# Four chained cross-attention layers on one core: layer 3's row maximum subtracted by VectorE, with new step orders, fewer waits and lighter VectorE steps

## The chip, the core and the metric

The kernel runs on one core of a Trainium2 chip. Four compute engines work side by side, each through its own list of instructions in order: TensorE (PE in the profile; its weight loads are PEld), VectorE (DVE), ScalarE (ACT) and GpSimd (POOL); SyncE (SP) starts the DMAs. They are tied together by semaphores alone. The metric is the device time of one execution in microseconds; the time before is 1492.05 us, the median of 3 runs.

## The reference

128 sequences of 64 tokens with 128 features pass through four layers, each with a context of the same size. Cut to what matters:

```python
x = L0(x, ctx)   # 16 heads of 8, masked softmax attention, layer norm, relu FFN, layer norm
x = L1(x, ctx)   # 16 heads of 8, softmax attention, gelu FFN
x = L2(x, ctx)   # pooled context, agreement softmax over tokens, sigmoid gate, layer norm
# L3: 16 heads of 64
normed = x * rsqrt(mean(x ** 2) + eps) * norm_w
scores = einsum('bhqd,bhkd->bhqk', split(normed @ wq), split(ctx @ wk))
attn = softmax(scores)
x = x + merge(einsum('bhqk,bhkd->bhqd', attn, split(ctx @ wv))) @ wo

# L2's agreement, one number for each token
agreement = sum(text_proj * vision_proj, axis=-1)
```

## The kernel before

The 128 sequences are cut into 16 groups of 8 (512 tokens). A group's work is cut into named steps, and each engine runs its steps of all groups in one written order: `PLANS` holds for each engine a list of `step@number`, the step of group g is placed at `TURN * g + number`, and `program()` sorts by that. Only the order that comes out matters; nothing waits for the numbers. So the engines work on three groups at once: while a group is in layer 3, the next one (marked ') is in layer 1 and the one after (marked '') in layer 0. What one engine does between one S3(0) and the next is called a turn here.

The steps that the text speaks of, with layers 0 and 1 as l, halves u, tiles t:

- `q`, `k`, `v` (PE): projections; `qm`, `km`, `vm` take them from PSUM to SBUF, masked by head (ScalarE, VectorE, VectorE).
- `S` (PE): scores of a half into four banks; `max` (DVE): the negated row maximum `negmax`, in bf16; `shift` (PE): one bf16 product of an identity with `negmax`, which adds it to the bank; `exp` (ACT): bank to `prob`; `sum` (DVE): row sums and their reciprocal; `norm` (POOL): `prob` times the reciprocal; `PT` (PE): transposes; `probT` (ACT); `O` (PE): 64x32 products with `Vm`; `ctx` (DVE); `o` (PE): output projection.
- Layer 3 has the same chain in four parts m = 0 to 3 with banks e = 0, 1 and halves h: `S3`, `max3`, `shift3`, `exp3` (two ACTIVATEs of 256 columns for each bank), `sum3`, `norm3`, `PT3`, `prob3T`, `O3`, `ctx3`, `out3`. `rows` (PE) and `rms_rows` (DVE) give the scale that `exp3` needs.
- Layer 2: `agree` (DVE) multiplies the text by a vector for each sequence, `ag` (PE) sums it over features by a product with a matrix of ones, `amax`, `route`, `gate_pre` follow.

The eight PSUM banks are given out by a table (`BANKS`); a step that takes a bank waits until the last holder has been read (`EMPTIED_BY`). The bank of `S3` is free after `exp3`. The places in the code: `S3` waits for every K3 and Q3 step by itself, 16 waits for m = 0:

```python
for p in range(PAIRS):
    if m == 0:
        pe.wait_ge(*k3_ready(g, p))
        pe.wait_ge(*q3_ready(g, p))
```

## Time and profile before

| | |
|---|---|
| median of 3 runs (lowest, highest) | 1492.05 us (1490.93, 1493.82) |
| the profiled execution | 1493.37 us, of which the span of instructions is 1491.8 us |
| busy in the span | PE 1399.8, DVE 1074.7, ACT 955.0, POOL 504.2 us |
| mean granted TensorE clock | 0.993 of full |

Busy time counts an instruction from its start to its end. Matmuls overlap, so a busy TensorE is not one at its limit: how long a step holds the engine is read from the start of the next step. In the rows a f32 product of `order` counts as two matmul records in the profile.

### The profile page before, as it was taken

Reading aid. Unit: us, or ns where it says so; the run is one execution under the profiler, and the core shown is the slowest. Engines: PE = TensorE matmul, PEld = TensorE weight load, DVE = VectorE, ACT = ScalarE, POOL = GpSimd, SP = SyncE. Lnnn points to the kernel's source line nnn. Section 1 sums busy time; section 2 is a strip of 40 time slices with the busy share of each in tenths; the row PEclk is TensorE's granted clock in tenths of the full one; section 3 lists DMA queues with packets and bytes.
Section 4 is the critical chain, followed back from the end, with each engine's and each line's share of the span. In section 5 each row is a group of like instructions: output and inputs, shape, how many; then the busy total and the mean of one; then the engine's idle time right before and its main releaser. Section 6 shows DMA issues by size and latency. Waiting matters only on the chain.

```text
span 1491.8 us, 48987 instructions
## 1 busy us (share of the span) xinstructions
PE 1399.8 (94%) x20359; PEld 1031.9 (69%) x20359; DVE 1074.7 (72%) x2647; ACT 955.0 (64%) x1879; POOL 504.2 (34%) x539
## 2 busy tenths in 40 slices
PE   5689999999999999999999999999999999999887
PEld 4356767767676676767767776776767767686666
DVE  6467778676776867778676777867678686776743
ACT  4365657576666756767576676757667676666645
POOL 3141524224251332514224251432425233251412
PEclk9899999999999999999999999999999999999999
DMA  4000000000000000000000000000000000000000
GB/s 144 15 2 2 17 9 17 9 16 10 2 17 9 17 9 2 17 9 17 9 16 10 1 18 8 17 9 8 18 1 17 9 16 10 1 10 2 2 9 9
DMA packets 27799, 20.03 MB, mean 13 GB/s; under 512 B 1088, under 2 KB 27200, under 8 KB 27328
## 3 DMA queue, kind: packets, MB, share of 16 engines
q1 hardware_dynamic: 27584, 16.90, 3.9%
q8 instruction: 167, 2.74, 0.8%
q14 instruction: 48, 0.39, 0.1%
HBM read 12.70 MB, written 4.19 MB: 11 GB/s over the span
## 4 chain that ended last, share of the span: by engine, by line
PE 79%; ACT 7%; DVE 6%; POOL 4%; issue 4%; DMA 0%; SPq 0%; POOLq 0%; DVEq 0%; ACTq 0%
PE bank L751 65%; PE bank L760 14%; ACT V L1114 2%; POOL prob L1202 2%; ACT prob L1132 2%; POOL prob L1182 1%; ACT K L1109 1%; DVE sums L1465 1%; DVE negmax L1311 1%; DVE z L1376 1%; POOL rstd L1189 0%; ACT probT L1064 0%; ACT room L1091 0%; DVE stats L1361 0%; DVE sums L1316 0%
## 5 line engine op out<-in xcount | busy, mean ns | idle before, releaser
L1182 POOL TENSOR_TENSOR prob<-prob,rinv 128x512 f32<-128x512 f32 x256 | 262.0, 1047 | 357.3 <-DVE rinv L1318 357.1
L760 PE MATMUL bank<-cst,prob 128*128 128x128 f32 x1536 | 213.7, 277 | 15.1 <-POOL prob L1182 7.1
L760 PEld LDWEIGHTS bank<-cst,prob 128*128 128x128 f32 x1536 | 174.3, 141 | 66.3 <-issue 37.5
L1202 POOL TENSOR_TENSOR prob<-prob,rinv 128x512 f32<-128x512 f32 x128 | 132.0, 1042 | 199.5 <-DVE rinv L1469 199.5
L1311 DVE TENSOR_REDUCE negmax<-bank 128x8 bf16<-128x512 f32 x256 | 161.3, 681 | 41.8 <-PE bank L751 41.1
L1064 ACT ACTIVATE probT<-bank 128x512 f32<-128x512 f32 x256 | 138.5, 599 | 75.0 <-PE bank L760 74.7
L1057 ACT ACTIVATE prob<-bank 128x512 f32<-128x512 f32 x256 | 141.0, 612 | 70.1 <-PE bank L751 70.0
L1316 DVE TENSOR_REDUCE sums<-prob 128x8 f32<-128x512 f32 x256 | 167.3, 653 | 17.8 <-ACT prob L1057 16.9
L1186 POOL TENSOR_TENSOR var_eps<-mv,ln_eps 128x4 f32<-128x4 f32 x48 | 15.1, 314 | 384.3 <-DVE mv L1366 384.3
L1132 ACT ACTIVATE prob<-bank,rms_rows 128x256 f32<-128x256 f32 x256 | 102.7, 481 | 46.4 <-PE bank L751 46.4
L751 PE MATMUL bank<-negmax,ident_b 128*128 128x512 bf16 x384 | 124.3, 383 | 6.4 <-DVE negmax L1311 5.1
L751 PE MATMUL bank<-wt,Q 128*128 128x128 f32 x1024 | 126.1, 277 | 0.1
L751 PEld LDWEIGHTS bank<-wt,Q 128*128 128x128 f32 x1024 | 121.5, 192 | 6.1 <-issue 1.3
L751 PE MATMUL bank<-room,wt 128*128 128x512 f32 x256 | 124.0, 599 | 0.0
L1459 DVE TENSOR_REDUCE negmax<-bank 128x8 bf16<-128x512 f32 x128 | 81.6, 669 | 38.7 <-PE bank L751 38.6
L1145 ACT ACTIVATE Q<-bank 128x512 f32<-128x512 f32 x128 | 75.1, 605 | 50.9 <-PE bank L751 50.2
L1114 ACT ACTIVATE V<-bank 128x512 f32<-128x512 f32 x128 | 70.6, 606 | 39.1 <-PE bank L751 38.9
L1140 ACT ACTIVATE prob3T<-bank 128x512 f32<-128x512 f32 x128 | 73.0, 613 | 30.8 <-PE bank L760 29.4
L1109 ACT ACTIVATE K<-bank 128x512 f32<-128x512 f32 x128 | 74.5, 618 | 28.1 <-PE bank L751 28.0
L1465 DVE TENSOR_REDUCE sums<-prob 128x8 f32<-128x512 f32 x128 | 84.6, 661 | 10.8 <-ACT prob L1132 10.5
L1330 DVE TENSOR_SCALAR half_ctx<-bank,cst,vec 128x126 f32<-128x126 f32 (+1 forms) x128 | 46.1, 401 | 60.5 <-PE bank L751 60.5
L751 PE MATMUL bank<-prob3T,V 64*64 64x64 f32 x4096 | 77.7, 221 | 12.7 <-issue 11.5
(168 smaller groups left out, 2952.1 us busy)
## 6 DMA issues: line engine op xcount, KB each, us to landing
x_in<-in_x SPq DMA_DIRECT2D x16, 256.0 KB, 3.0
c_in<-in_ctx SPq DMA_DIRECT2D x16, 256.0 KB, 3.8
out<-y SPq DMA_DIRECT2D x16, 256.0 KB, 2.3
Q<-in_split_weights SPq DMA_DIRECT2D x1, 1536.0 KB, 8.4
wt<-in_weights SPq DMA_DIRECT2D x1, 1024.0 KB, 10.6
wt<-in_weights SPq DMA_DIRECT2D x1, 640.0 KB, 5.4
wt<-in_weights SPq DMA_DIRECT2D x4, 128.0 KB, 10.4
cst<-in_constants SPq DMA_DIRECT2D x1, 229.0 KB, 2.7
```

What stands on the lines that cost most here:

```text
L751: return nc.tensor.matmul(o, lhsT, rhs, start=start, stop=stop, skip_group_check=True)
L760: last = nc.tensor.transpose(o[:, k * P:(k + 1) * P], src(k), ident)
L1057: nc.scalar.activation(prob[l][:, t].rearrange("p c k -> p (c k)"), bank(g, "S", l, u, t)[:, :], ACT.Exp, scale=SCALE8).then_inc(exp_ready ...
L1064: nc.scalar.activation(probT[:, t].rearrange("p s q -> p (s q)"), bank(g, "PT", l, u, t)[:, :], ACT.Identity).then_inc(probT_ready.sem, 1)
L1109: nc.scalar.activation(K3[:, p].rearrange("p b k -> p (b k)"), bank(g, "k3", p)[:, :], ACT.Identity)\
L1114: nc.scalar.activation(V3[:, b // 2, b % 2].rearrange("p j d -> p (j d)"), bank(g, "v3", b)[:, :], ACT.Identity).then_inc(v3_ready.sem, 1)
L1132: last = nc.scalar.activation(prob3[:, m % 2, :, i, :].rearrange("p (t e) k -> p t e k", e=2)[:, :, e, :], bank(g, "S3", m, e)[:, 256 * i: ...
L1182: nc.gpsimd.tensor_tensor(pr, pr, ri, ALU.mult).then_inc(norm_ready.sem, 1)
L1202: nc.gpsimd.tensor_tensor(pr, pr, ri, ALU.mult).then_inc(norm3_ready.sem, 1)
L1311: nc.vector.tensor_reduce(negmax[l][:, t, :], bank(g, "S", l, u, t)[:, :].rearrange("p (c k) -> p c k", c=8), AX.X, ALU.max, negate=True). ...
L1316: nc.vector.tensor_reduce(sums[l][:, t, :], prob[l][:, t], AX.X, ALU.add).then_inc(sum_ready.sem, 1)
L1465: nc.vector.tensor_reduce(sums3[:, m % 2, 4 * h:4 * h + 4].rearrange("p j i -> p (j i)"), prob3[:, m % 2, 4 * h:4 * h + 4].rearrange("p j ...
```

## The change

- Layer 3: `shift3` leaves TensorE. A new VectorE step `sub3` reads the bank, adds `negmax3` (now f32) along each row and writes f32 to `prob3`; `exp3` then works in place on `prob3` in SBUF. The bank of `S3` is free after `sub3`.
- `km` moves from VectorE to ScalarE (two ACTIVATEs with scale and bias).
- `agree` is gone: `ag` is now eight f32 products of 64 columns, each with a column of `gv` repeated 128 times as the weights, where it was one of 512 columns with the ones.
- `vm` copies only the columns that the mask keeps (256 of 512 for each of two instructions); the rest of `Vm` is cleared once by GpSimd at the start.
- `O` waits for one `probT` signal instead of four; `S3(0)` for two signals instead of 16.
- All of `PLANS` and `BANKS` is new; `TURN` is the same.

```diff
@@ PLANS (one line of each engine's new list)
+            cT@0.7520 xT@2.1145 q.0@9.4806 k.0@9.7888 vis@11.1723 v.1@13.1118 v.0@13.1515 S.0.0@15.5739
...
-            "S3": lambda g, m, e: exp3_ready(g, m, e), "PT3": lambda g, m, h: prob3T_ready(g, m, h),
+            "S3": lambda g, m, e: shifted3(g, m, e), "PT3": lambda g, m, h: prob3T_ready(g, m, h),
...
-                    for t in range(QUAD):
-                        pe.wait_ge(*probT_ready(g, l, u, t))
+                    pe.wait_ge(*max((probT_ready(g, l, u, t) for t in range(QUAD)), key=lambda ready: ready[1]))
...
-                    pe.wait_ge(*agree_in_ready(g))
-                    mm(bank(g, "ag")[:, :], ones[:, :], agree_in).then_inc(ag_filled.sem, 1)
+                    pe.wait_ge(*ffn_ready(g, 1))
+                    pe.wait_ge(*gv_ready(g))
+                    for b in range(GB):
+                        rows = slice(b * L, b * L + L)
+                        last = mm(bank(g, "ag")[:, rows], gv[:, cg, 1, b:b + 1].broadcast_to([P, P]), x1T[1][:, rows],
+                                  start=(b == 0))
+                    last.then_inc(ag_filled.sem, 1)
...
-                    for p in range(PAIRS):
-                        if m == 0:
-                            pe.wait_ge(*k3_ready(g, p))
-                            pe.wait_ge(*q3_ready(g, p))
+                    if m == 0:
+                        pe.wait_ge(*k3_ready.whole(g))
+                        pe.wait_ge(*q3_ready.whole(g))
...
-                elif kind == "shift3":
-                    m, e = index
-                    pe.wait_ge(*max3_ready(g, m, e))
-                    mm(bank(g, "S3", m, e)[:, :], ident_b[:, :],
-                       negmax3[:, m % 2, e, :].unsqueeze(2).broadcast_to([P, 8, L]), start=False)\
-                        .then_inc(shifted3.sem, 1)
...
+                elif kind == "km":
...
+                    for k in range(2):
+                        last = nc.scalar.activation(Km[l][:, :, k, :], bank(g, "k", l)[:, :].rearrange("p (b k) -> p b k", b=GB),
+                                                    ACT.Identity, bias=bkm[:, l, k:k + 1], scale=m_c2[:, k:k + 1])
+                    last.then_inc(km_ready.sem, 1)
...
+                        own = prob3[:, m % 2, :, i, :].rearrange("p (t e) k -> p t e k", e=2)[:, :, e, :]
+                        last = nc.scalar.activation(own, own, ACT.Exp, scale=rms_rows[:, 2 * m + i:2 * m + i + 1])
...
+            pool.memset(Vm[:, :, :, :, :], 0.0).then_inc(vm_cleared, 1)
...
-                        last = nc.vector.tensor_tensor(Vm[:, :, 2 * u:2 * u + 2, k, :], both,
-                                                       m_vc[:, k, :].unsqueeze(1).unsqueeze(1).broadcast_to([P, 2, 2, P]),
-                                                       ALU.mult)
+                        own = Vm[:, :, k, 2 * u:2 * u + 2, :].rearrange("p l j (n c d) -> p l (j n) c d", c=2, d=8)
+                        last = nc.vector.tensor_copy(own[:, :, :, k, :], both[:, :, :, k, :])
...
-                elif kind == "agree":
...
+                elif kind == "sub3":
+                    m, e = index
+                    dve.wait_ge(*max3_ready(g, m, e))
+                    own = prob3[:, m % 2].rearrange("p (t e) i k -> p e i t k", e=2)[:, e]
+                    nc.vector.tensor_tensor(own, bank(g, "S3", m, e)[:, :].rearrange("p (i t k) -> p i t k", i=2, t=4),
+                                            negmax3[:, m % 2, e, :].rearrange("p (i t) -> p i t", i=2).unsqueeze(3)
+                                            .broadcast_to([P, 2, 4, L]), ALU.add).then_inc(shifted3.sem, 1)
```

Three places of the new order, in the turn that holds S3(0) of group 6. First TensorE from S3(0) (the first row with `K,Q`) on, before. `rms_own` is `rows`, the three rows with `c_high` and `c_low` are `k`, `negmax` rows are `shift` and `shift3`, `room` is S of layer 1, `prob` is PT3:

```order
L751 MATMUL bank<-rms_own,cst 128x8
L751 MATMUL bank<-K,Q 64x64 x32
L751 MATMUL bank<-c_high,w_high 128x512
L751 MATMUL bank<-c_low,w_high 128x512
L751 MATMUL bank<-c_high,w_low 128x512
L751 MATMUL bank<-negmax,ident_b 128x512 x5
L751 MATMUL bank<-K,Q 64x64 x32
L751 MATMUL bank<-negmax,ident_b 128x512
L751 MATMUL bank<-room 128x2x64 x16
L751 MATMUL bank<-negmax,ident_b 128x512
L760 MATMUL bank<-cst,prob 128x128 x4
```

The same place after the change:

```order
L769 MATMUL bank<-K,Q 64x64 x32
L769 MATMUL bank<-rms_own,cst 128x8
L769 MATMUL bank<-c_high,w_high 128x512
L769 MATMUL bank<-c_low,w_high 128x512
L769 MATMUL bank<-c_high,w_low 128x512
L769 MATMUL bank<-negmax,ident_b 128x512
L769 MATMUL bank<-K,Q 64x64 x32
L769 MATMUL bank<-negmax,ident_b 128x512 x2
L769 MATMUL bank<-room 128x2x64 x16
L778 MATMUL bank<-cst,prob 128x128 x8
L769 MATMUL bank<-K,Q 64x64 x32
```

The `shift3` products are gone, `rows` has moved behind S3(0), and both PT3 steps now stand directly behind S(1,0) of the next group.

Second, VectorE from the first `max3` of the group, before. L1311 is `max` of layers 0 and 1, L1459 `max3`, L1293 `km`, L1465 and L1469 `sum3`:

```order
L1455 COPY rms_rows<-bank 128x8
L1459 TENSOR_REDUCE negmax<-bank 128x8 x2
L1293 TENSOR_SCALAR room<-bank,vec,m_c 128x8x64 x2
L1465 TENSOR_REDUCE sums<-prob 128x8
L1469 RECIPROCAL rinv<-sums 128x8
L1459 TENSOR_REDUCE negmax<-bank 128x8
L1465 TENSOR_REDUCE sums<-prob 128x8
L1469 RECIPROCAL rinv<-sums 128x8
L1459 TENSOR_REDUCE negmax<-bank 128x8
L1311 TENSOR_REDUCE negmax<-bank 128x8 x3
```

The same place after the change, where L1470 is `max3`, L1476 `sub3`, L1483 and L1487 `sum3`:

```order
L1470 TENSOR_REDUCE negmax<-bank 128x8
L1466 COPY rms_rows<-bank 128x8
L1470 TENSOR_REDUCE negmax<-bank 128x8
L1476 TENSOR_TENSOR prob<-bank,negmax 128x2x4x64 x2
L1470 TENSOR_REDUCE negmax<-bank 128x8 x2
L1483 TENSOR_REDUCE sums<-prob 128x8
L1487 RECIPROCAL rinv<-sums 128x8
L1483 TENSOR_REDUCE sums<-prob 128x8
L1487 RECIPROCAL rinv<-sums 128x8
L1476 TENSOR_TENSOR prob<-bank,negmax 128x2x4x64 x2
L1329 TENSOR_REDUCE negmax<-bank 128x8 x3
```

Two `sub3` stand where `km` stood, all four `max3` of S3(0) and S3(1) come ahead of the first `sum3`, and the `sub3` of S3(1) come behind both `sum3` of S3(0).

Third, ScalarE ahead of the first `exp3` of the group (L1124 is Q3, L1071 ln_out, L1047 qm, L1132 `exp3`, L1057 `exp`), before:

```order
L1124 ACTIVATE Q<-bank 128x512 x6
L1071 ACTIVATE x2T<-bank,vec 128x512
L1124 ACTIVATE Q<-bank 128x512 x2
L1047 ACTIVATE room<-bank,bqm,cst 128x8x64 x2
L1132 ACTIVATE prob<-bank,rms_rows 128x4x64 x4
```

And after (L1151 Q3, L1098 ln_out, L1084 `exp`, L1063 qm, L1078 `km`, L1160 `exp3`):

```order
L1151 ACTIVATE Q<-bank 128x512 x6
L1098 ACTIVATE x2T<-bank,vec 128x512
L1151 ACTIVATE Q<-bank 128x512 x2
L1084 ACTIVATE prob<-bank 128x512
L1063 ACTIVATE room<-bank,bqm,cst 128x8x64 x2
L1078 ACTIVATE room<-bank,bkm,m_c 128x8x64 x2
L1160 ACTIVATE prob<-prob,rms_rows 128x4x64 x4
```

`km` of layer 1 and one `exp` of layer 0 now stand between qm and the first `exp3`.

## Rows read from the trace of the kernel before

**Rows 1.** The page's span and its busy time of each engine.
```profile
span 1491.8 us, 48987 instructions
PE 1399.8 (94%) x20359; PEld 1031.9 (69%) x20359; DVE 1074.7 (72%) x2647; ACT 955.0 (64%) x1879; POOL 504.2 (34%) x539
```
**Rows 2.** The page's chain that ended last, by engine.
```profile
PE 79%; ACT 7%; DVE 6%; POOL 4%; issue 4%; DMA 0%; SPq 0%; POOLq 0%; DVEq 0%; ACTq 0%
```
**Rows 3.** Timeline of TensorE (start, length): S3(0) of groups 2 and 13.
```profile
321.66 1.16 PE L751 MATMUL bank<-K,Q 64*64 64x64 f32 x64 [0.27 <-issue]
...
1299.36 1.04 PE L751 MATMUL bank<-K,Q 64*64 64x64 f32 x56 [0.25 <-issue]
```
**Rows 4.** Windows of a turn: start:end, length, busy PE, PEld, DVE, ACT, POOL; clock.
```profile
678.64:692.86 14.22, 12.35 (x322) 8.70 (x322) 12.18 (x24) 9.82 (x21) 5.35 (x5) 1.00 0.14 39
692.86:716.02 23.16, 22.84 (x534) 20.06 (x533) 17.48 (x43) 15.90 (x33) 16.14 (x16) 1.00 0.01 4
716.02:767.49 51.47, 51.04 (x421) 35.27 (x420) 37.18 (x97) 33.67 (x65) 9.66 (x12) 1.00 0.02 6
```
**Rows 5.** Timeline of TensorE in that turn, from S3(0) to S3(2).
```profile
678.64 1.16 PE L751 MATMUL bank<-K,Q 64*64 64x64 f32 x64 [0.25 <-issue]
...
686.49 0.63 PE L760 MATMUL bank<-cst,prob 128*128 128x128 f32 x4 [0.20 <-POOL prob L1202]
...
687.48 1.16 PE L751 MATMUL bank<-K,Q 64*64 64x64 f32 x64
```
**Rows 6.** Timeline of VectorE at the same place: two max3, km, one sum3.
```profile
679.82 1.29 DVE L1459 TENSOR_REDUCE negmax<-bank 128x8 bf16<-128x512 f32 x2 [1.23 <-PE bank L751]
681.03 1.52 DVE L1293 TENSOR_SCALAR room<-bank,vec,m_c 128x512 f32<-128x512 f32 x2
682.91 0.69 DVE L1465 TENSOR_REDUCE sums<-prob 128x8 f32<-128x512 f32 x1 [0.37 <-ACT prob L1132]
```
**Rows 7.** Timeline of ScalarE there: qm, then four exp3.
```profile
678.30 1.44 ACT L1047 ACTIVATE room<-bank,bqm,cst 128x512 f32<-128x512 f32 x2 [0.26 <-PE bank L751]
681.24 1.57 ACT L1132 ACTIVATE prob<-bank,rms_rows 128x256 f32<-128x256 f32 x4 [1.49 <-PE bank L751]
```
**Rows 8.** Timeline of GpSimd there: norm3.
```profile
683.91 1.04 POOL L1202 TENSOR_TENSOR prob<-prob,rinv 128x512 f32<-128x512 f32 x1 [9.87 <-DVE rinv L1469]
```
**Rows 9.** Timeline of TensorE: three shifts, out3 and what follows.
```profile
793.62 0.82 PE L751 MATMUL bank<-negmax,ident_b 128*128 128x512 bf16 x3
794.28 1.95 PE L751 MATMUL bank<-wt,Q 128*128 128x128 f32 x16
795.99 0.47 PE L751 MATMUL bank<-c_high,w_high 128*128 128x512 f32 x1
```
**Rows 10.** Timeline of TensorE: ag with the ones, and what follows.
```profile
646.72 1.02 PE L751 MATMUL bank<-room,ones 128*128 128x512 f32 x2
647.67 0.56 PE L751 MATMUL bank<-probT,Vm 64*32 64x128 f32 x24
```
**Rows 11.** Timeline of TensorE: gv, four records of 8 columns, and what follows.
```profile
659.28 0.29 PE L751 MATMUL bank<-vis,wt 128*128 128x8 f32 x2
...
659.65 0.64 PE L760 MATMUL bank<-cst,x_in 128*128 128x128 f32 x4
```
**Rows 12.** Groups by line and form (count, busy us, mean ns): nearest to the new instructions.
```profile
L1304 DVE TENSOR_TENSOR Vm<-bank,m_vc 128x512 f32<-128x512 f32 x64 | 39.9, 681 | 11.4 <-PE bank L751 11.4
L1087 ACT ACTIVATE room<-room 128x512 f32<-128x512 f32 x16 | 10.1, 632 | 34.7 <-DVE room L1391 34.7
L1057 ACT ACTIVATE prob<-bank 128x512 f32<-128x512 f32 x256 | 141.0, 612 | 70.1 <-PE bank L751 70.0
```
**Rows 13.** Timeline of TensorE in group 0: lnF behind o.
```profile
48.80 1.09 PE L760 MATMUL bank<-cst,z 128*128 128x128 f32 x4 [5.72 <-DVE z L1376]
```

**Rows 14.** Timeline of TensorE: v, eleven records of 256 columns, and what follows.
```profile
717.00 0.28 PE L751 MATMUL bank<-wv_low,c_high 128*128 128x256 f32 x1
...
718.32 3.60 PE L751 MATMUL bank<-x2T,wt 128*128 128x512 f32 x8
```

## What was predicted before the run

> **What bounds the kernel now.** I read the page's busy times first: TensorE is busy for 1399.8 of the 1491.8 us, VectorE for 1074.7 [rows 1]. The chain of waits, followed back from the end, runs 79% over TensorE [rows 2], so a TensorE instruction that goes is worth its time, unless something else fills the place. But 21% of the chain lies elsewhere, and the question is where. S3(0) starts at 321.66 us in group 2 and at 1299.36 us in group 13 [rows 3]: eleven turns of 88.9 us each.
>
> I then cut one turn into three stretches by the windows view [rows 4]: from S3(0) to S3(3) (14.22 us), from there to o(1) of the next group (23.16 us), and the rest (51.47 us). The reader is to see VectorE beside TensorE. In the first two stretches together, 37.38 us, VectorE is busy 12.18 + 17.48 = 29.66 us and so idle for 7.7; this is where the softmax of two or three layers stands together. In the third it has 14 us to spare. TensorE's own idle time in the first is 14.22 - 12.35 = 1.9 us, against 0.3 and 0.4 us in the others. So the first stretch runs at the pace of the softmax chain, and the rest at TensorE's, at full granted clock (1.00, the 2.4 GHz level). The timeline names a wait of this chain: PT3 waits for norm3 on GpSimd [rows 5].
>
> **What goes: 128 shift3.** Three shifts at 793.62 us are followed at 794.28 by out3, so one holds TensorE for 0.22 us [rows 9]. Eight in a turn: 1.76 us, 28.2 us over 16 groups. That is the most that this part can give by itself.
>
> **What comes: ag in eight pieces.** Before, it holds TensorE from 646.72 to 647.67, 0.95 us [rows 10]. After, it is 16 records of 64 columns, each with full 128x128 f32 weights. Records of 8 columns with such weights take 0.37 / 4 = 0.092 us each [rows 11]; records of 128 columns in out3 take 1.71 / 16 = 0.107 us [rows 9]. 64 columns lie between: 1.47 to 1.71 us. I take 0.10 each, 1.60 us: +0.65 us in a turn (bounds +0.5 to +0.76). The Trainium skill has a rule that speaks against this part (TensorE: Matmul & The Clock Gate, section LDWEIGHTS): a weight load costs by its columns, an estimated 107 ns for 128, however little is multiplied. By it ag would cost 1.71 us and the forecast below would rise by about 1.8 us; the 8-column records at 0.092 us disagree slightly, and the trace decides.
>
> **VectorE.** sub3 reads a bank and an SBUF operand like the old vm, 0.68 us [rows 12]; its like, two max3 in a row, start 0.605 us apart (679.82, then 681.03) [rows 6], so eight sub3 hold VectorE for 4.9 us. Out of the first two stretches go km (1.52 us) [rows 6]; in comes one vm step, now two copies of half the columns. Half of 0.68 is 0.34, the whole 0.68: 0.7 to 1.4 us; I take 0.75, nearer the half since fewer elements are moved. Together 29.66 - 1.5 + 4.9 + 0.75 = 33.8 us. The relief by vm, agree and the other km lies in the third stretch, which has room already: nothing gained there.
>
> **ScalarE** gets km, at the price of qm, 1.44 us for a pair [rows 7], twice a turn. It has 4.4 us idle in the first stretch and 17.8 in the third, which cover it except ahead of the first exp3 (below). exp3 now reads SBUF: 632 ns for 512 columns from SBUF against 612 from a bank [rows 12], so about 0.02 us more each. The Trainium skill (VectorE: DVE Perf Modes, section on the TRN2 errata) gives ScalarE 52 cycles more for an SBUF source, an estimate of 43 ns; by it the walk below grows by 0.2 us. The rows show half of it.
>
> **The first stretch, walked in the new order** (us from the start of S3(0); bank reuse is met everywhere). S3(0) ends at 1.16, k at 2.1. VectorE: max3 1.2, rms_rows, max3 1.9, sub3 2.5 and 3.1, ending at 3.75; then the two max3 of S3(1) until 4.9. ScalarE: qm, then km, which cannot start before k ends: 2.15 to 3.6; four exp3 at about 0.38 [rows 7] until 5.15. Then sum3 (norm3 starts 1.0 us after it: 682.91, 683.91 [rows 6, 8]) at 5.25, norm3 6.25 to 7.3 and 7.3 to 8.3. PT3 starts at 7.4 and 8.45, S3(2) at 8.9. Before, the later PT3 started at 686.49 - 678.64 = 7.85 and S3(2) at 8.84 [rows 5]. So four shift3 (0.9 us) have gone ahead of S3(2), and nothing is gained: the two sub3 delay exp3 and km holds ScalarE. I put the whole first stretch at 0 (bounds: 1.3 us gained, all six of its shift3; 1.0 us lost, if sum3 of S3(1) is late as well, since its sub3 stand behind two sum3 on VectorE).
>
> **The second stretch** loses two shift3, 0.43 us. The steps that shift3 and the late bank release delayed have more work before them in the new order (v, out3 and a PT now stand inside it), which I put at another 0.4: -0.8 (bounds -1.3 to +0.5). **The third** pays the 0.65 of ag and saves waits: TensorE idles 0.25 us before S3(0) for nothing that the profile shows [rows 5], where 16 waits are queued; O has three waits fewer, 0 to 0.2 us for each of four. I put the savings at 0.75: -0.1 (bounds -0.6 to +0.76).
>
> **Sum.** 0 - 0.8 - 0.1 = -0.9 us a turn. There are 15 full turns; the first and the last ones overlap with the edges, so I count 14: -12.6 us. At the start TensorE waits 5.72 us for lnF behind o [rows 13]; the new order has more projections between the two. I take -3 (bounds 0 to -6). The end is a chain with little else beside it: what shift3 (0.22) gives, sub3 (0.6) takes, while VectorE waits there for TensorE anyway: 0 (bounds -1 to +2). GpSimd's clearing of Vm lies before the constants have landed: nothing; if that cover is gone the first vm waits for it, and GpSimd writes 512 columns in 1.04 us [rows 8]: 4.2 us at the most for the 2048 columns of Vm, an estimate. In all -16: the profiled execution's 1493.37 us (span 1491.8, 1.6 around it) would become 1477; it ran 1.3 above the median, so against the median of 1492.05 I forecast **1476 us**.
>
> **Rivals.**
> - *The chain is hidden after all* (22%): the sub3 free the banks before exp3, and the order lets S3 and PT3 start when TensorE gets there. Then all eight shift3 count and ag costs 0.5: -1.76 + 0.5 - 0.75 = -2.0 a turn, -28 in 14, -3 at the start: about 1461 us. For it: TensorE is 94% busy [rows 1]. Against it: the walk.
> - *VectorE eats it* (12%): the first stretch loses 0.9: no change, 1487 to 1494 us.
> - *VectorE becomes the bound* (16%), slower. If its idle time in the first two stretches stays 7.7 us, because the chain makes it wait as before, they take 33.8 + 7.7 = 41.5 us. They now hold more TensorE work that stood in the third: two v, each six records of 0.12 (eleven take 1.32 [rows 14]), out3 of 1.71 [rows 9], and a PT of four transposes, 0.63 at the most [rows 5]. That is 3.15 to 3.8, of which I take 3.6, so the mark to compare with is 37.4 + 3.6 = 41.0; with the third's -0.1 it turns slower when VectorE's idle time is above 7.3 us. At 8.5 it costs +1.2 a turn: about 1508 us. At 7.7 it costs 0.4: 1498. Its place is the sub3 of S3(1) behind two sum3. For it: nothing in the trace shows that VectorE can be packed closer there. Against it: my walk finds VectorE without gaps from 5.25 us on.
>
> **Numbers.** The likeliest case has 50%, with its own range of 1466 to 1487. With the rivals' shares the range that leaves out 2 in 10 is 1458 to 1497. 0.2% (3 us) is what a measurement of this kernel can tell: below 1489.1 is faster (72%), to 1495.0 the same (12%), above slower (16%).
>
> **What would show it.** Right: TensorE records fewer by 128 for shift3 and more by 14 a group for ag; ag from its start to the next step 1.5 to 1.7 us; S3(0) to S3(2) near 8.9 us, with PT3 waiting for norm3 by more than the 0.20 us of now; VectorE near 34 us busy in the first two stretches and less than 7.3 idle; a turn near 88.0. Wrong: a turn of 87 or less with S3(2) at 8 us (the chain was hidden); a turn of 89 or more (VectorE bounds); new idle time of TensorE in the third stretch, which I have as none, behind gelu, ag or the layer norms; or a start that differs by more than 6 us.

## The result, and the profile after

The changed kernel takes 1510.66 us (median of 3 runs, 1509.43 to 1510.67) against 1492.05 us: a ratio of 1.0123, 95% interval 1.0103 to 1.0143. It is slower by 1.2%, where 1476 us was forecast. The profiled execution has a span of 1507.8 us, 16.0 us more than the 1491.8 of before.

The page's first rows, which answer to [rows 1], show no engine whose busy time would explain it. TensorE has 96 records more (16 groups times 14 for ag, less 128 shift3) and is busy for 3.7 us more, VectorE is as busy as before, ScalarE has got km:

```profile
span 1507.8 us, 49130 instructions
PE 1403.5 (93%) x20455; PEld 1058.2 (70%) x20455; DVE 1072.7 (71%) x2693; ACT 1007.9 (67%) x1943; POOL 505.0 (33%) x540
```

The windows view, cut at S3(0) of group 0 and at S3(0) of group 13, says where the 16 us are (start:end, length, then busy PE, PEld, DVE, ACT, POOL, the granted clock, and the DMA engines' busy share and GB/s). After:

```profile
0.00:149.26 149.26, 108.41 (x1048) 72.39 (x1048) 82.69 (x243) 73.75 (x130) 40.98 (x50) 0.99 0.13 40
149.26:1306.22 1156.96, 1122.70 (x16613) 851.37 (x16612) 866.64 (x2161) 813.36 (x1572) 406.41 (x429) 0.98 0.04 11
1306.22:1507.82 201.60, 172.38 (x2796) 134.42 (x2795) 123.32 (x290) 120.77 (x242) 57.56 (x61) 0.94 0.02 6
```

Before, the same cuts:

```profile
0.00:142.89 142.89, 108.88 (x1036) 70.74 (x1037) 94.44 (x258) 68.00 (x120) 40.54 (x49) 0.95 0.14 42
142.89:1299.36 1156.47, 1119.47 (x16534) 831.52 (x16534) 866.00 (x2118) 771.03 (x1522) 406.44 (x430) 1.00 0.04 11
1299.36:1491.84 192.48, 171.49 (x2790) 129.68 (x2790) 114.28 (x272) 116.00 (x238) 57.19 (x60) 0.98 0.02 6
```

The start lost 6.4 us, the end 9.1 us, and the 13 turns between them nothing (+0.5 us): 88.96 us each before, 89.00 after. A profile that is read only in its steady part would show two equal kernels.

**The start.** TensorE's timeline shows one long wait, for the load of group 1's text:

```profile
16.85 0.43 PE L769 MATMUL bank<-pooled,wt 128*128 128x8 f32 x2
27.45 1.11 PE L778 MATMUL bank<-cst,x_in 128*128 128x128 f32 x4 [10.17 <-DMA x_in<-in_x]
```

In the new order xT of group 1 stands ahead of v and S(0,0) of group 0. Its load goes into the one buffer x_in, which is free when GpSimd has made xb of group 0; GpSimd's and SyncE's timelines show that step behind the splitting of weights, and the load behind it:

```profile
18.28 4.64 POOL L1191 TENSOR_TENSOR w_low<-Q,w_high 128x1024 fp32r<-128x1024 f32 x2 [15.58 <-ACT w_high L1069]
22.88 1.26 POOL L1201 TENSOR_TENSOR xb<-x_in,bo_rows 128x512 f32<-128x512 f32 x1
24.25 0.38 SPq L726 DMA_DIRECT2D x_in<-in_x  x1
```

**The turn.** In the turn of group 6 the stretches that answer to [rows 4] are:

```profile
684.04:698.30 14.26, 12.21 (x318) 9.39 (x317) 12.43 (x25) 11.11 (x23) 4.08 (x4) 0.88 0.01 2
698.30:724.34 26.04, 26.04 (x563) 23.53 (x563) 20.92 (x50) 19.08 (x39) 17.47 (x17) 1.00 0.08 24
724.34:772.68 48.34, 48.34 (x404) 32.83 (x402) 33.19 (x91) 32.35 (x61) 9.76 (x12) 1.00 0.02 6
```

The first stretch is no shorter although six shift3 left it, and its clock is 0.88. TensorE's timeline (the place of [rows 5]) shows a new wait, ahead of S(1,0) of the next group:

```profile
684.04 1.16 PE L769 MATMUL bank<-K,Q 64*64 64x64 f32 x64
...
687.58 0.60 PE L769 MATMUL bank<-negmax,ident_b 128*128 128x512 bf16 x2
690.24 1.60 PE L769 MATMUL bank<-room 32*128 32x128 f32 x32 [2.05 <-ACT prob L1084]
691.77 1.97 PE L778 MATMUL bank<-cst,prob 128*128 128x128 f32 x8
693.66 1.41 PE L769 MATMUL bank<-K,Q 64*64 64x64 f32 x64
```

S(1,0) takes a bank that an exp of layer 0 (L1084) must empty, and on ScalarE that exp stands behind km (L1078) and four exp3 (L1160), against [rows 7]:

```profile
686.36 1.45 ACT L1078 ACTIVATE room<-bank,bkm,m_c 128x512 f32<-128x512 f32 x2 [0.76 <-PE bank L769]
687.71 1.69 ACT L1160 ACTIVATE prob<-prob,rms_rows 128x256 f32<-128x256 f32 x4
689.30 1.55 ACT L1084 ACTIVATE prob<-bank 128x512 f32<-128x512 f32 x3
```

VectorE's two sub3 (L1476) ran until 687.86, each about 0.7 us long. The first had ended at 687.26 when the first exp3 started at 687.71, so there km is the later of the two. GpSimd's norm3, which answers to [rows 8], starts 6.40 us after S3(0), where it was 5.27:

```profile
686.58 1.28 DVE L1476 TENSOR_TENSOR prob<-bank,negmax 128x512 f32<-128x512 f32 x2
690.44 2.04 POOL L1228 TENSOR_TENSOR prob<-prob,rinv 128x512 f32<-128x512 f32 x2 [11.34 <-DVE rinv L1487]
```

Behind the wait the granted clock falls to 0.50, the 1.2 GHz level, as windows of 2 us show (busy PE, clock):

```profile
688.00:690.00 2.00, 0.19 (x1) 1.00 0.00 0
690.00:692.00 2.00, 1.76 (x33) 0.71 0.00 0
692.00:694.00 2.00, 2.00 (x20) 0.50 0.04 8
694.00:696.00 2.00, 2.00 (x95) 0.94 0.00 0
```

**The end.** Group 15's timeline, from lnT(2) on:

```profile
1455.31 1.01 PE L778 MATMUL bank<-cst,x2T 128*128 128x128 f32 x4 [2.95 <-DVE x2T L1430]
1460.70 1.09 PE L778 MATMUL bank<-cst,z 128*128 128x128 f32 x4 [4.39 <-DVE z L1394]
...
1465.43 0.51 PE L769 MATMUL bank<-yn_high,w_high 128*128 128x512 f32 x1
...
1472.22 2.10 PE L769 MATMUL bank<-K,Q 64*64 64x64 f32 x128 [0.91 <-ACT Q L1151]
...
1479.40 2.09 PE L778 MATMUL bank<-cst,prob 128*128 128x128 f32 x8 [4.77 <-POOL prob L1228]
```

Three projections (v3(0), k3(0), v3(7)) that stood in such waits before now stand between lnF(2) at 1460.70 and the first q3 at 1465.43, and the clock from 1456 to 1464 us is 0.50.

**ag**, against [rows 10], holds TensorE from 739.51 to 741.25, 1.74 us:

```profile
739.51 1.90 PE L769 MATMUL bank<-x1T,gv 128*128 128x64 f32 x16
741.25 0.61 PE L778 MATMUL bank<-cst,prob 128*128 128x128 f32 x4
```

### The profile page after: what moved, and what is told of

Read it like the earlier page. It is cut to its first block, busy times and chain, and to the rows that moved or that the text cites. A ratio compares the mean times of both kernels' runs of the same rounds, so it can differ in the third digit from the quotient of the medians.

```text
span 1507.8 us, 49130 instructions
## 1 busy us (share of the span) xinstructions
PE 1403.5 (93%) x20455; PEld 1058.2 (70%) x20455; DVE 1072.7 (71%) x2693; ACT 1007.9 (67%) x1943; POOL 505.0 (33%) x540
## 4 chain that ended last, share of the span: by engine, by line
PE 82%; DVE 8%; ACT 5%; POOL 3%; issue 3%; DMA 0%; SPq 0%; ACTq 0%; DVEq 0%; POOLq 0%
PE bank L769 67%; PE bank L778 14%; ACT prob L1160 2%; DVE negmax L1329 1%; DVE sums L1483 1%; POOL prob L1208 1%; POOL prob L1228 1%; ACT room L1078 1%; DVE negmax L1470 1%; DVE prob L1476 1%; ACT probT L1091 1%; POOL rstd L1215 1%; DVE sums L1334 1%; DVE z L1394 1%; DVE stats L1379 0%
## 5 line engine op out<-in xcount | busy, mean ns | idle before, releaser
L778 PE MATMUL bank<-cst,prob 128*128 128x128 f32 x1536 | 226.4, 286 | 15.4 <-POOL prob L1228 9.3
L778 PEld LDWEIGHTS bank<-cst,prob 128*128 128x128 f32 x1536 | 181.1, 147 | 52.6 <-issue 33.1
L1084 ACT ACTIVATE prob<-bank 128x512 f32<-128x512 f32 x256 | 144.6, 599 | 65.0 <-PE bank L769 64.9
L1329 DVE TENSOR_REDUCE negmax<-bank 128x8 bf16<-128x512 f32 x256 | 161.7, 676 | 34.3 <-PE bank L769 34.1
L1160 ACT ACTIVATE prob<-prob,rms_rows 128x256 f32<-128x256 f32 x256 | 112.0, 509 | 28.2 <-DVE prob L1476 24.1
L769 PE MATMUL bank<-room,wt 128*128 128x512 f32 x256 | 119.1, 593 | 0.0
L769 PE MATMUL bank<-room 32*128 32x128 f32 x2048 | 77.3, 290 | 32.8 <-ACT prob L1084 24.7
L1470 DVE TENSOR_REDUCE negmax<-bank 128x8 f32<-128x512 f32 x128 | 83.2, 672 | 24.7 <-PE bank L769 24.4
L769 PEld LDWEIGHTS bank<-room 32*128 32x128 f32 x2048 | 68.0, 198 | 43.7 <-issue 40.4
L769 PE MATMUL bank<-negmax,ident_b 128*128 128x512 bf16 x256 | 89.6, 390 | 6.4 <-DVE negmax L1329 6.1
L1483 DVE TENSOR_REDUCE sums<-prob 128x8 f32<-128x512 f32 x128 | 85.0, 664 | 12.7 <-ACT prob L1160 12.4
L769 PEld LDWEIGHTS bank<-K,Q 64*64 64x64 f32 x4096 | 70.3, 142 | 24.9 <-issue 21.2
```

The costliest lines, as they stand in the source:

```text
L769: return nc.tensor.matmul(o, lhsT, rhs, start=start, stop=stop, skip_group_check=True)
L778: last = nc.tensor.transpose(o[:, k * P:(k + 1) * P], src(k), ident)
L1084: nc.scalar.activation(prob[l][:, t].rearrange("p c k -> p (c k)"), bank(g, "S", l, u, t)[:, :], ACT.Exp, scale=SCALE8).then_inc(exp_ready ...
L1160: last = nc.scalar.activation(own, own, ACT.Exp, scale=rms_rows[:, 2 * m + i:2 * m + i + 1])
L1329: nc.vector.tensor_reduce(negmax[l][:, t, :], bank(g, "S", l, u, t)[:, :].rearrange("p (c k) -> p c k", c=8), AX.X, ALU.max, negate=True). ...
L1470: nc.vector.tensor_reduce(negmax3[:, m % 2, e, :], bank(g, "S3", m, e)[:, :].rearrange("p (c k) -> p c k", c=8), AX.X, ALU.max, negate=Tru ...
```

## The experiments

Each run's ratio is to the kernel before, which ran again beside each group of experiments (medians 1490.2 to 1491.6 us). The last three columns are of the run's one profile, cut as above: time of the first S3(0), mean of 13 turns, S3(0) of group 13 to the end (us). The 88.55 us a turn that some expectations name for the changed kernel is not this mean of 89.00 but the sum of the medians of its three stretches, which stand in the next section.

| run | ratio (95%) | first S3(0) | turn | end |
|---|---|---|---|---|
| before | 1 | 142.89 | 88.96 | 192.48 |
| changed | 1.0123 (1.0103 to 1.0143) | 149.26 | 89.00 | 201.60 |
| e1_start | 1.0073 (1.0058 to 1.0088) | 142.45 | 88.92 | 201.06 |
| e2_exp_early | 1.0166 (1.0134 to 1.0197) | 149.84 | 89.28 | 197.57 |
| e3_shift3 | 1.0370 (1.0350 to 1.0390) | 150.29 | 91.42 | 207.54 |
| e4_fill | 1.0103 (1.0084 to 1.0121) | 149.57 | 88.70 | 200.61 |
| e5_sub3_alone | 1.0461 (1.0439 to 1.0482) | 143.37 | 93.24 | 204.16 |
| e6_tail | 1.0103 (1.0081 to 1.0124) | 152.61 | 88.85 | 198.96 |
| e7_three | 1.0032 (1.0018 to 1.0046) | 142.47 | 88.72 | 198.00 |
| e8_waits | 0.9958 (0.9942 to 0.9974) | 142.12 | 88.35 | 188.89 |
| e9_old_order | 1.0632 (1.0590 to 1.0674) | 154.34 | 94.63 | 204.06 |
| e10_warm | 1.0020 (1.0010 to 1.0030) | 142.70 | 88.72 | 195.37 |
| e11_agree | 1.0098 (1.0081 to 1.0114) | 148.74 | 88.90 | 198.76 |
| e12_best | 1.0000 (0.9991 to 1.0010) | 142.08 | 88.54 | 195.25 |
| e13_km_vector | 1.0326 (1.0305 to 1.0347) | 157.64 | 90.41 | 202.37 |
| e14_km_scalar | 1.0194 (1.0174 to 1.0213) | 149.70 | 90.05 | 194.46 |
| e15_waits_vm | 0.9977 (0.9966 to 0.9989) | 142.40 | 88.69 | 189.75 |

**e1_start.** In the plan of group 1 (negative numbers: alongside group 0; xT and cT on TensorE, with their followers on ScalarE and VectorE):

```diff
-PE  xT@-76.9011 cT@-70.9197    ACT c_high@-71.2842    DVE xT@-64.3212
+PE  xT@-58.3031 cT@-58.2031    ACT c_high@-59.1081    DVE xT@-59.8031
```

> The changed kernel, with the text transposes xT and the context transposes cT of group 1 moved on TensorE from ahead of v and S(0,0) of group 0 to behind S(0,1) of group 0 (c_high on ScalarE and the xT copy on VectorE moved to match). Theory A: the changed kernel lost 6.4 us up to the first S3(0) (149.26 against 142.89 us) because xT of group 1 waits 10.2 us for its load and everything of group 0 stands behind it in TensorE's list; then the first S3(0) starts some 6 us earlier, near 143, and the whole takes about 1504 us against 1510.7. Rival: the start is held by GpSimd's splitting of weights and by the softmax of group 0, so the wait only moves: first S3(0) within 2 us of 149, 1509 to 1511 us.

Theory A held: 1502.45 us, the first S3(0) at 142.45 us. S(0,0) of group 0 starts at 20.69 us; its products stood at 31.46 before the edit. The place of these transposes cost the changed kernel all that it lost at the start.

**e2_exp_early.** In the plans of groups 2 to 14:

```diff
-PE shift.0.0.0 behind k.1        ACT exp.0.0.0 behind km.1, exp3.0.1, exp3.0.0
+PE shift.0.0.0 ahead of k.1      ACT exp.0.0.0 ahead of km.1
```

> The changed kernel, with the first exp of layer 0 of the group after next (whose bank S(1,0) takes) moved on ScalarE ahead of km and exp3, and its shift on TensorE ahead of k. Theory A: S(1,0) waits 2.05 us because that exp stands behind km and four exp3 on ScalarE; then S(1,0) starts at about 4.3 instead of 6.2 us after S3(0), the granted clock does not fall to 0.5 behind the wait, and a turn takes 87.0 to 87.6 us instead of 88.55: 1495 to 1500 us. Rival: the chain max3, sub3, exp3, sum3, norm3, PT3 sets the pace, so the wait only moves from S(1,0) to PT3, which still starts at 7.5 to 8 us: a turn stays within 0.3 us of 88.55, 1507 to 1512 us.

The rival held in its mechanism, not in its time: the median is 1517.0 us, above the rival's 1512, and the profiled execution (1509.6 us) was the fastest of the four. S(1,0) starts at 4.04 us after S3(0) (687.42), and TensorE then waits as long, or longer, for PT3:

```profile
691.46 1.17 PE L768 MATMUL bank<-room 32*128 32x128 f32 x32
695.13 2.08 PE L777 MATMUL bank<-cst,prob 128*128 128x128 f32 x8 [2.49 <-POOL prob L1227]
```

PT3 starts at 7.71 us, where it starts at 7.6 us (median) without the edit. So the named wait, for exp, is not the cause: the chain max3, sub3, exp3, sum3, norm3 sets the place. Why the other three executions took 7 to 11 us longer than the profiled one stays open.

**e3_shift3.** sub3 taken back in the new order:

```diff
@@ VectorE
-                elif kind == "sub3":
@@ TensorE
+                elif kind == "shift3":
-    last = nc.scalar.activation(own, own, ACT.Exp, ...)
+    last = nc.scalar.activation(own, bank(g, "S3", m, e)[:, 256 * i:256 * (i + 1)]..., ACT.Exp, ...)
```

> The changed kernel and its order, with sub3 taken back alone: shift3 is a bf16 product on TensorE again, each at the place in TensorE's list at whose time its sub3 ran, and exp3 reads the bank. Theory A: sub3 (0.6 us each on VectorE, in the chain ahead of exp3) cancels in the turn what the eight products cost TensorE (1.76 us): the turn stays within 0.6 us of 88.55, 1503 to 1519 us. Rival 1: sub3 is what made the change slower: the turn falls by 1 us or more, below 1497 us. Rival 2: sub3 gives its whole 1.76 us and the other parts lose more: 1532 us or above.

Rival 2 held: 1546.8 us, 91.42 us a turn. In this order sub3, with the earlier release of its bank, is worth 2.4 us a turn, more than the 1.76 us of products that it spares. So in the new order the part in the title is not what made the kernel slower.

**e4_fill.** At S(1,0), once the first of its banks is free:

```diff
+                        for n in range(14):
+                            mm(bank(g, "S", l, u, early)[:, 0:2 * P], ident_b[:, :],
+                               causal_pick[:, :, :].rearrange("p n a -> p (n a)"))
```

> The changed kernel, with 14 products more that have no use (bf16, 256 columns, overwritten by the next step) at the place where TensorE waits for the bank of S(1,0), in groups 2 to 13; nothing else differs. Theory A: the wait itself stays, but the granted clock, which falls to 0.5 for some 3.5 us behind it, stays at 1.0, and the turn falls by 0.7 to 1.4 us: 1493 to 1502 us. Rival: the steps behind the wait follow the chain over VectorE, ScalarE and GpSimd, so that the clock costs nothing: within 0.2 us a turn, 1508 to 1512 us.

Between the two: 1506.2 us. The products fill the wait, and PT3 waits for norm3 alone:

```profile
686.62 1.69 PE L768 MATMUL bank<-causal_pick,ident_b 128*128 128x256 bf16 x14
688.68 1.17 PE L768 MATMUL bank<-room 32*128 32x128 f32 x32 [0.37 <-issue]
690.21 0.63 PE L777 MATMUL bank<-cst,prob 128*128 128x128 f32 x4 [0.36 <-POOL prob L1236]
```

The clock of the first stretch is 1.00, and S3(2) starts 9.13 us after S3(0) instead of 9.62, but a turn gains 0.3 us only (the ratio's interval overlaps that of the changed kernel; the turns in the two profiles differ). Most of what the clock takes there, the chain would take anyway.

**e5_sub3_alone.** The order of before, with shift3 off TensorE and sub3 behind each max3:

```diff
-            PE   shift3.0.0 ... shift3.3.1        DVE max3.0.0 max3.0.1 km.1
+            PE                                    DVE max3.0.0 sub3.0.0 max3.0.1 sub3.0.1 km.1
```

> The kernel before and its order, with one part of the change alone: shift3 taken off TensorE and sub3 (f32 negmax3, exp3 in place, bank free after sub3) put on VectorE straight behind its max3. Theory A: in the changed kernel's order taking sub3 back cost 36 us, so sub3 itself gains; in the order of before it gains too, but less, since there exp3 follows at once and sub3 (0.6 us) lengthens the chain: 0.3 to 1.2 us a turn, 1472 to 1487 us. Rival 1: the whole 1.76 us a turn or more, below 1470 us. Rival 2: VectorE and the longer chain eat it, 1490 us or above.

Rival 2 held, far above its 1490 us: 1561.7 us, 93.24 us a turn. VectorE now runs without gaps between km, sum3, max3 and sub3 of both parts, and the second exp3 pairs wait for it on ScalarE:

```profile
709.39 0.91 ACT L1149 ACTIVATE prob<-prob,rms_rows 128x256 f32<-128x256 f32 x2 [0.70 <-DVE prob L1479]
711.50 0.91 ACT L1149 ACTIVATE prob<-prob,rms_rows 128x256 f32<-128x256 f32 x2 [1.20 <-DVE prob L1479]
```

**e6_tail.** In the plan of the last group, on TensorE:

```diff
-lnT.2@124.67 lnF.2@124.83 v3.0@126.85 k3.0@129.93 v3.7@131.95 ... S3.0@139.31 S3.1@140.20 rows@140.48
+lnT.2@124.67 v3.0@124.70 k3.0@124.73 v3.7@124.76 lnF.2@124.83 ... rows@138.50 S3.0@139.31 S3.1@140.20
```

> The changed kernel, with the order of the last group alone changed on TensorE: v3(0), k3(0) and v3(7) ahead of lnF(2) instead of behind it, and rows ahead of S3(0) (which is how the kernel before has them). Theory A: of the 9.1 us lost behind S3(0) of group 13 some 2 to 4 us come from those three products, which stand between lnF(2) and q3 at half clock, and from rows: the time from lnF(2) to S3(0) falls from 11.5 to about 9.5 us, the whole to 1506 to 1509 us. Rival: S3(0) there follows the chain over VectorE and ScalarE (yn, its split, Q3), so nothing comes: 1509.5 to 1511 us.

The end falls by 2.6 us (201.60 to 198.96) and the median, 1508.5 us, is in theory A's range, but not for its reason: from lnF(2) to S3(0) it is 11.2 us still, since the first q3 now waits 2.4 us for VectorE (yn_low). Of the 2.6 us, 1.2 came up to S3(0) of group 15 and 1.4 behind it. The intervals of the two ratios overlap, and the start of this profile is 3.4 us later than that of the changed kernel.

**e7_three** has the edits of e1, e4 (in groups 2 to 15) and e6 together.

> The changed kernel with three order edits together: xT and cT of group 1 later (as in e1_start), the 14 products without use at the wait of S(1,0) (as in e4_fill, here in groups 2 to 15), and the last group's order (as in e6_tail). Theory A: the losses lie at separate places and add up: 8 us at the start, 4.5 in the turns, some 3 more from the clock in groups 14 and 15, 2 to 4 in the tail: 1490 to 1495 us. Rival: they share one cause, or one gives back what the other brings: 1497 us or above.

1496.0 us, midway between the two numbers (1495 and 1497): by the medians, 14.6 of the 18.6 us that the changed kernel lost came back.

**e10_warm** adds to e7_three, in the last group, products without use at six waits; four stand here, the other two are 6 products at S3(0) and 16 at O3(1):

```diff
+            WARM = {("lnT", (2,)): 24, ("lnF", (2,)): 9, ("q3", (4,)): 20, ("PT3", (0, 0)): 42}
```

> As e7_three, and in the last group TensorE also gets products without use at six places where it waits (lnT(2), lnF(2), the first q3, S3(0), PT3(0,0), O3(1)). Theory A: what is left of the tail's loss against the kernel before is the clock: behind those waits it is at 0.57 to 0.77 of full, and q3 alone takes 1.6 us more than before: the stretch from S3(0) of group 13 to the end falls from 198.0 to about 194.5 us, the whole to 1491 to 1493.5 us. Rival: the tail follows the chain over the other engines, and the clock costs under 1 us of it: 1495 to 1497 us.

Theory A held with three quarters of its size: the end falls by 2.6 us to 195.37 and its clock is 1.00. The median is 1493.6 us; the intervals of the two ratios overlap, so the size rests on the two profiles.

```profile
1296.11:1491.48 195.37, 181.37 (x2941) 1.00 0.02 6
```

**e11_agree.** ag and agree as before, in the changed kernel:

```diff
+    nc.vector.tensor_tensor(seqs(agree_in), seqs(x1T[1][:, :]), over_tokens(gv[:, cg, 1, :]), ALU.mult)
-    for b in range(GB): last = mm(bank(g, "ag")[:, rows], gv[:, cg, 1, b:b + 1].broadcast_to([P, P]), ...)
+    mm(bank(g, "ag")[:, :], ones[:, :], agree_in)
```

> The changed kernel with one relief of VectorE taken back: agree is a VectorE step again (behind ffn) and ag one product with the ones, in place of eight of 64 columns. Theory A: in the third stretch TensorE has no idle time and VectorE has some, so ag's longer hold of TensorE (1.73 against 0.95 us in the traces) is paid in full: a turn falls from 88.55 to about 87.8 us, the whole to 1497 to 1501 us. Rival: the turn follows the softmax chains or VectorE, so that ag is hidden, or agree (0.7 us) only takes its place in the chain ahead of ag: 1508 to 1512 us.

1505.4 us, between the two numbers. The rival held for the turn (88.90 against 89.00 us); 2.8 us came at the end. ag is short again, and TensorE waits for agree (L1398) instead:

```profile
736.98 1.56 DVE L1398 TENSOR_TENSOR room<-x1T,gv 128x512 f32<-128x512 f32 x1
```

```profile
738.68 1.10 PE L772 MATMUL bank<-room,ones 128*128 128x512 f32 x2 [0.54 <-DVE room L1398]
```

**e12_best** is e10_warm with the edit of e11_agree.

> The changed kernel with the order edits of e7_three, the products without use of e10_warm and the old agree and ag of e11_agree. Theory A: the gains add up: e7_three's 1496 less 3.5 us of the tail and 11 of ag: 1480 to 1485 us, faster than both kernels. Rival: without ag's gain and with the tail's chain, 1492 to 1496 us, no faster than the kernel before.

1490.06 us, ratio 1.0000: neither number held, and with five edits the changed kernel is level with the kernel before.

**e9_old_order** has all the parts of the change in the order and banks of before.

```diff
-PLANS, BANKS of the changed kernel
+PLANS, BANKS of before, without shift3 and agree; DVE sub3 behind max3; ACT km.1 behind qm.1, km.0 at its old time
```

> All the parts of the change (sub3, km on ScalarE, ag in eight pieces, vm as copies, fewer waits) in the order and banks of the kernel before, with only what must move: sub3 straight behind max3, km on ScalarE behind qm or at the time of its old place. Theory A: the new orders lose the time at both edges, and the parts alone do no harm: start and tail as in before, a turn of 87.5 to 88.7 us, 1472 to 1492 us. Rival: the parts (the longer chain max3, sub3, exp3 with km ahead of it on ScalarE, and ag) cost the time, and the new order only repairs it: 1500 us or above.

The rival held: 1586.6 us, 94.63 us a turn. The parts cost the time, and the new order won most of it back.

**e13_km_vector** and **e14_km_scalar** move km alone: back to VectorE in the changed kernel, and to ScalarE in the kernel before.

```diff
@@ e13_km_vector, against the changed kernel
-ACT qm.1 km.1 exp3.0.1        DVE sub3.0.0 max3.1.1
+ACT qm.1 exp3.0.1             DVE sub3.0.0 km.1 max3.1.1
@@ e14_km_scalar, against the kernel before
-ACT qm.1 exp3.0.0             DVE max3.0.1 km.1 sum3.0.1
+ACT qm.1 km.1 exp3.0.0        DVE max3.0.1 sum3.0.1
```

> The changed kernel with km taken back alone: two VectorE steps again (bias and scale), for layer 1 behind the two sub3 of S3(0), for layer 0 near its old time. Theory A: km on ScalarE holds exp3 back by 0.5 us (it ends at 687.71 where sub3 ended at 687.2), but on VectorE it holds max3 and sum3 back by 1.2 us, so the first PT3 starts as late or later (7.6 us or more after S3(0)) and a turn takes 88.4 to 89.5 us: 1508 to 1525 us. Rival: km on ScalarE is what made the turn not fall: PT3 starts at 7.1 us or earlier, a turn takes 88.0 us or less, 1503 us or below.

> The kernel before and its order with one part of the change alone: km on ScalarE (for layer 1 straight behind qm, ahead of exp3), gone from VectorE. Theory A: ScalarE waits there for k and then holds exp3 back by about 1 us, which the chain up to PT3 pays, less what VectorE gains: a turn of 89.0 to 90.0 us, 1496 to 1512 us. Rival: VectorE's 1.2 us per km is worth more than ScalarE's: 1490 us or below.

Theory A held for both, beyond its numbers: 1538.1 and 1519.6 us. Of the longer spans, 8.4 us (e13_km_vector, against the changed kernel) and 6.8 us (e14_km_scalar, against the kernel before) lie ahead of the first S3(0), the rest mostly in the turns. In e13_km_vector exp3 starts earlier (3.31 us after S3(0), against 3.67), but km holds VectorE for 1.43 us ahead of the next max3 and sum3, and PT3 starts at 8.54 us. In e14_km_scalar km waits for k and exp3 (L1163) stands behind it, 3.43 us after S3(0) (691.86) instead of 2.60:

```profile
693.96 1.45 ACT L1082 ACTIVATE room<-bank,bkm,m_c 128x512 f32<-128x512 f32 x2 [0.99 <-PE bank L771]
695.29 1.57 ACT L1163 ACTIVATE prob<-bank,rms_rows 128x256 f32<-128x256 f32 x4
```

**e8_waits** and **e15_waits_vm** take into the kernel before the two parts that lengthen no chain.

```diff
-                    for t in range(QUAD):
-                        pe.wait_ge(*probT_ready(g, l, u, t))
+                    pe.wait_ge(*max((probT_ready(g, l, u, t) for t in range(QUAD)), key=lambda ready: ready[1]))
```

and the two waits of S3(0); e15_waits_vm has the copies of vm as well.

> The kernel before with one part of the change alone: O waits for one probT signal instead of four, and S3(0) for two signals instead of 16. Forecast's step: these waits cost TensorE some 0.25 us at S3(0) and 0 to 0.2 us at each of four O, 0.75 us a turn in all (with other small waits): 1479 to 1488 us. Rival: the waits are met already and their handling is hidden behind the products that are still running: a turn falls by at most 0.3 us, 1487 to 1492 us.

> The kernel before and its order with the two parts of the change that add nothing to a chain: fewer waits (as in e8_waits) and vm as copies of half the columns, with the rest of Vm cleared once. Theory A: vm (0.75 us instead of 1.3) lies where VectorE has room, so it adds nothing measurable to the fewer waits: 1483 to 1487 us. Rival: it lets VectorE reach the steps behind it sooner: 1480 us or below.

Theory A held for e8_waits: 1485.4 us, faster than both kernels (its profile, of 1481.1 us, is of the fastest execution). S3(0) starts 0.22 us behind rows, where [rows 5] shows 0.25 us of idle time besides:

```profile
672.23 0.28 PE L770 MATMUL bank<-rms_own,cst 128*128 128x8 f32 x2
672.45 1.16 PE L770 MATMUL bank<-K,Q 64*64 64x64 f32 x64
```

vm added nothing that can be measured: 1487.2 us, at the upper edge of theory A.

## Why the prediction was wrong

The median of 1510.66 us lies above the stated range of 1458 to 1497. The sum forecast -15.6 us for the profiled execution, and +16.0 came: 31.6 us apart, of which the start holds 9.4, the turns 13.1 and the end 9.1.

**"At the start ... I take -3": the first step that failed.** It was +6.4, beyond the 6 us that the forecast itself named as a sign of being wrong. I read one wait of before that the new order would shorten [rows 13] and did not walk the first 30 us of the new order, where xT of group 1 had moved ahead of its own load. e1_start shows it: with that place mended the start is 0.4 us better than before, so even then -3 was too much. There the wait for lnF is indeed short:

```profile
49.84 0.63 PE L777 MATMUL bank<-cst,z 128*128 128x128 f32 x4 [1.17 <-DVE z L1393]
```

It is 1.17 us where it was 5.72, but lnF itself starts at 49.84, 1.0 us later than before: 4.5 us of idle time were filled, and almost nothing of that reached the first S3(0).

**"The end ...: 0 (bounds -1 to +2)": the second.** It was +9.1. I compared the cost of the new and old steps there and not the order of the last groups, nor the clock behind their waits. By the profiles 2.6 us lie in the order of four steps of the last group (e6_tail), 1.0 more came back in e7_three, which also fills the wait of S(1,0) in groups 14 and 15, and another 2.6 with the clock (e10_warm). Taking ag back gives 2.8 alone (e11_agree), but nothing beside these (195.25 against 195.37 us). What e10_warm still has over before, 2.9 us, is about 1 us in each of the last two turns and 1 us behind S3(0) of group 15. There "what shift3 gives, sub3 takes" does not hold either: the first PT3 starts 7.18 us after S3(0) (7.09 in e10_warm), before 6.38. The cause of the rest stays open.

**"-0.9 us a turn": the third.** From the starts of all steps in groups 2 to 12 the stretches have these medians:

| stretch | before | after | forecast | came |
|---|---|---|---|---|
| S3(0) to S3(3) | 13.69 | 14.16 | 0 | +0.5 |
| to o(1) | 23.23 | 26.14 | -0.8 | -1.1, with 4.0 us moved in |
| the rest | 51.51 | 48.25 | -0.1 | +0.8, with 4.0 us moved out |

The steps that moved are v(0), v(1), one PT and an out3; they hold TensorE for 4.0 us by these medians, where the forecast took 3.6 (by which -0.7 and +0.3 came).

The mechanism of the first stretch was right: the chain over sub3 and km hides what the products free. Its size was not. The walk has PT3 at 7.4 and 8.45 us and S3(2) at 8.9; PT3 came at 7.6 and 8.6 and S3(2) at 9.6, of which e4_fill shows 0.5 to be the clock behind TensorE's wait, a term that the walk lacks. The term that failed most is in the rest: ag came to 1.74 us, not 1.60, and the 0.75 us that fewer waits were to save there did not show. In the order of before they do gain something: e8_waits gains 0.6 us a turn in its profile, 0.4 if its 6.3 us are laid on 15 turns. Where that went in the new order stays open.

**ag and the rule.** 16 records of 64 columns take 0.109 us each, as the 128 columns of out3 do (0.107, [rows 9]): a record with full f32 weights costs the same for half the columns. The Trainium skill (TensorE: Matmul & The Clock Gate, section LDWEIGHTS) says that a weight load costs by its own columns; the estimate of 1.71 us by it, which I set aside for the 8-column records (0.092 us each), was the better one: the trace, with 1.74 us, agrees.

**VectorE.** Right: two copies of vm take 0.76 us (0.75 was taken), and in the first two stretches VectorE is busy for 12.43 + 20.92 = 33.4 us (33.8) and idle for the other 6.95 of 40.30 us, under the 7.3 from which the rival decides. So that rival did not happen in the changed kernel. Its times, 1498 to 1508 us, which leave out the -3 us of the start that the other sums have, come near the measured one by luck: the loss lies at the two ends, of which it says nothing. A VectorE without gaps that the next exp3 waits for, which it describes, is seen in the old order, in e5_sub3_alone at 93 us a turn. The turns themselves came out as the rival "VectorE eats it" has them, unchanged, though the first stretch lost 0.5 us and not 0.9.

**What the change is, then.** Its two chain-lengthening parts, sub3 and km on ScalarE, cost 69 and 29 us by the ratios, each alone, in the order of before (e5_sub3_alone, e14_km_scalar); all parts together cost 94 (e9_old_order). In the new order the same two parts gain: taking sub3 back costs 37 us (e3_shift3), taking km back 30 (e13_km_vector). The new order brings the turns to the level of before and loses 15.5 us at the two ends. For the start that is shown to be the order (e1_start); for the end, order and clock together are shown for 6.2 of the 9.1 us (201.60 to 195.37, e10_warm). The new order with all the old parts, and ag alone in the old order, were not run. Which of the remaining waits in the first stretch a better order could fill stays open: PT3(0,0) waits for norm3 there as soon as S(1,0) no longer waits (e2_exp_early, e4_fill), and as the kernel stands S3(2) can't go ahead of PT3, since its sub3 writes the prob3 that PT3 reads and waits for max3 alone; a third prob3 was not tried.

## What to carry to other kernels

Read a new order at its ends as closely as in its steady part: one step that waits for its load too early cost some 7 us here, while the turns came out level. A wait that gets filled is not yet time gained: see whether the step behind it starts earlier. A part that takes work off the busiest engine and puts a step into the chain that this engine waits for has no price of its own: sub3 cost 69 us in one order and gained 37 in the other, and only trying the part alone, in the order at hand, told that. And a wait that the profile names may only be the last of several: moving its cause (e2_exp_early) tells whether another stands right behind it.

## What the runs showed of the hardware

- **VectorE and GpSimd.** agree, which reads two SBUF tiles, takes 691 ns in group 15, where GpSimd does nothing, and 1554 ns (median) in e11_agree, where GpSimd's norm runs; in the kernel before it overlapped less and took 1072 ns. The view of one line (min/median/max) shows it:

```profile
L1398 DVE TENSOR_TENSOR room<-x1T,gv x16: 691/1554/1560, 114.5 to 1444.2; 128x512 f32<-128x512 f32 x16
```

  The Trainium skill (SBUF — State Buffer, section "SBUF: two separate sides") says that a VectorE step with two SBUF inputs and a GpSimd step that reads SBUF lock each other out for a whole instruction; the trace agrees: in e11_agree four norms ran from 733.94 to 737.99 us, and agree from 736.98 to 738.54. So removing agree relieved VectorE of the 1.07 us (median) that it held there, not only of its own 0.69.
- **The clock.** 2.05 us of idle time ahead of S(1,0) were followed by about 3.4 us at 0.50; with 14 small products in the wait it stayed at 1.00 through the first stretch (e4_fill). In the last group the clock fell behind waits of 3 to 5 us as well (0.94 from S3(0) of group 13 on), and with products in them it was 1.00 (e10_warm).
